# Four graph layers on eight cores: attention scores on 32x64 tiles into four PSUM banks, keys kept once, three PSUM uses moved

## The chip, the cores and the metric

The kernel runs on the 8 cores of one Trainium2 chip. Each core does an eighth of the graphs, with no exchange between cores. The metric is the device time of the slowest core in microseconds (us), the median of repeated runs.

## The reference

Four residual layers run one after the other over 128 graphs of 64 nodes with 384 features. Each is followed by a layer norm.

```
x = layernorm(x + digcn(x, adj))           # 2 inner layers
x = layernorm(x + attention_1(x, adj))     # 12 heads of 32
x = layernorm(x + attention_2(x, adj))     # 12 heads of 32, masked by adj
x = layernorm(x + relational(x, adj))      # 2 inner layers

# attention_1 (attention_2 has biases on q and k, a mask, and no last product)
q = x @ Wq.T; k = x @ Wk.T; v = x @ Wv.T + bv          # split into 12 heads of 32
scores = einsum('bqhd,bkhd->bhqk', q, k) * scale + bias
p = softmax(scores)
out = einsum('bhqk,bkhd->bqhd', p, v).reshape(b, n, h) @ Wo.T + bo
```

## The kernel before

A core holds 16 graphs as 8 pairs; a pair fills the 128 partitions with its 2 x 64 nodes. The work is a software pipeline of three stages (digcn, attention, relational), each of two layers, so 16 steps a stage; in one step of the attention stage TensorE transposes the probabilities of one pair, makes the values of a later one, the scores of another, mixes, transposes the input of the pair to come, and makes q or k for two pairs at a time. Every dense product is three fp32r matmuls per chunk (high and low parts), which is why TensorE has so much to do. A score matmul reads two heads, 64 rows of q, and streams 128 columns of keys, in which each head's keys stand in a half of the columns with zeros in the rows of the other head; ScalarE writes the keys twice, with a row mask, to build this. All eight PSUM banks are in use, and who may write a bank next is settled by semaphore waits; those and the order of the calls in each engine's body set the order of the work.

Of the kernel before, what the change touches and what calls it, by code (L numbers as in the profile page):

```python
# [6 lines left out]
def four_graph_layers(nc, x, adj, adj_t, weights, vectors, qk_bias, beta, out):  # L7
# [57 lines left out]
    with ctx:  # L65
# [73 lines left out]
        k_in = hidden_or_k[:, :].rearrange("p (b c x r n) -> p b c x r n", b=2, c=C, x=4, r=2)  # L139
        pair_rows = sb("pair_rows", [P, 2])  # L140
        k_bias_rows = sb("k_bias_rows", [P, 2, C])
# [36 lines left out]
        MIX_BANK, V_BANK = 2, 6  # L178
# [3 lines left out]
        ht_ps = bank[:, T_BANK, 0:D]  # L182
# [51 lines left out]
        k_rows_ready = semaphore("k_rows_ready")  # L234
# [106 lines left out]
        def turned(n):  # L341

            return bank[:, EARLY_T_BANK if RUN <= n < RUN + EARLY else T_BANK, 0:D]
# [58 lines left out]
        def qk_batch_at(s, item):  # L402

            return 1 - s % 2, item(2 + s % 2)

# [133 lines left out]
        def _(pe):  # L539
# [29 lines left out]
            def transpose_x(n):  # L569
                if n < PAIRS:  # L570
                    pe.wait_ge(x_loaded[n], 16)
                else:
                    pe.wait_ge(*fin_ready.upto(n - PAIRS))
                if n > 0 and turned_before(n) is not None:
                    pe.wait_ge(*xt_lo_ready.upto(turned_before(n)))
                if ht_lo_ready.has(n - 6):
                    pe.wait_ge(*ht_lo_ready.upto(n - 6))
                if n == RUN:
                    pe.wait_ge(*z_ready.upto(n - 6))
                for c in range(C):  # L580
                    last = nc.tensor.transpose(turned(n)[:, c * P:(c + 1) * P],  # L581
                                               source(n)[:, c * P:(c + 1) * P], ident[:, :])
                last.then_inc(xt_ready.sem, 1)

            def value(n, m, bk):
                if n == 1:
                    if m == 2:
                        pe.wait_ge(*value_raw[0].upto(1))
                elif n == 2:
                    pe.wait_ge(*(value_raw[m] if m < 2 else own_kept).upto(0))  # L590
                elif value_ready[m].has(n - 1):
                    read = value_raw[m] if m < 2 else own_kept
                    pe.wait_ge(*read.upto(n - 1))
                elif v_kept.has(n - 1):
                    pe.wait_ge(*v_kept.upto(n - 1))
                mat, source = m if n // PAIRS in DIGCN else 2, (xt_hi[:, n % 4], xt_lo[:, n % 4])
                token_major(bank[:, bk, 0:D], n, mat, *source).then_inc(value_ready[m].sem, 1)
# [100 lines left out]
            def features(first, m, chunks=range(C)):  # L698
                if 0 in chunks:
# [4 lines left out]
                    if m == 1:  # L704
                        pe.wait_ge(*m_out[0].upto(first + 1))
                    elif m_out[1].has(first - 1):
# [7 lines left out]
            def attention_steps():  # L714
# [9 lines left out]
                def attention_value(n):  # L724
# [7 lines left out]
                    token_major(bank[:, V_BANK, 0:D], n, 2, xt_hi[:, n % 4], xt_lo[:, n % 4]  # L732
                                ).then_inc(v_ready.sem, 1)

                def score(n):
# [4 lines left out]
                    for k in range(2):  # L740
                        if probs_t_kept[k].has(n - 1):
                            pe.wait_ge(*probs_t_kept[k].upto(n - 1))
                    for c in range(C):
                        for a in range(2):
                            rows = halves[a]
                            for g in range(2):
                                last = nc.tensor.matmul(bank[halves[g], a, c * P:(c + 1) * P],
                                                        q_in[rows, buf, c, j, halves[g]],
                                                        k_in[rows, buf, c, 2 * j + g].rearrange("p r n -> p (r n)"),
                                                        start=True, stop=True)  # L750
                            if c == C - 1:
                                last.then_inc(scores_ready[a].sem, 1)

                def mix(n):
# [4 lines left out]
                    if heads_ready.has(n - 1):  # L759
                        pe.wait_ge(*heads_ready.upto(n - 1))  # L760
                    for u in range(SUPERS):
# [14 lines left out]
                def transpose_heads(n):  # L776
                    pe.wait_ge(*heads_ready.upto(n))
                    pe.wait_ge(*xt_lo_ready.upto(n + 5))
# [5 lines left out]
                def body(s, item):  # L784
                    if item(5) is not None:
# [3 lines left out]
                    fill = item(6) is not None and item(6) // PAIRS == 3  # L789
                    if fill:  # L790
                        transpose_x(next_input(s, item))
# [6 lines left out]
                    if not fill:  # L798
                        transpose_x(next_input(s, item))
                    m, n = qk_batch_at(s, item)  # L800
                    if n is not None:
# [10 lines left out]
                        if m == 0 and ctx_summed.has(n - 1):  # L812
                            pe.wait_ge(*ctx_summed.upto(n - 1))
                        feature_major(TWO_AT[1 - m], n, m).then_inc(qk_ready[m].sem, 2)
                    if item(6) is not None and item(6) // PAIRS == 2:
                        project(item(6))
                    if item(5) is not None and item(5) // PAIRS == 2:
                        transpose_heads(item(5))
# [81 lines left out]
        def _(act):  # L900
# [122 lines left out]
            def attention_steps():  # L1023
# [17 lines left out]
                def keep_q(n):  # L1041
# [3 lines left out]
                    of = flat_bank[:, TWO_AT[1]:TWO_AT[1] + 2 * D]  # L1045
# [10 lines left out]
                def keep_k(n, r):  # L1056
# [4 lines left out]
                    act.wait_ge(k_rows_ready, 1)  # L1061
                    of = flat_bank[:, TWO_AT[0]:TWO_AT[0] + 2 * D].rearrange("p (c x n) -> p c x n", c=C, n=N)
                    if n // PAIRS == 2:
                        last = nc.scalar.activation(k_in[:, buf, :, :, r], of, ACT.Identity,
                                                    scale=pair_rows[:, r:r + 1])
                    else:
                        for c in range(C):
                            last = nc.scalar.activation(k_in[:, buf, c, :, r], of[:, c], ACT.Identity,
                                                        bias=k_bias_rows[:, r, c:c + 1],
                                                        scale=pair_rows[:, r:r + 1])  # L1070
                    last.then_inc(qk_kept[1].sem, 1)
# [8 lines left out]
                def body(s, item):  # L1080
                    if item(5) is not None:
# [5 lines left out]
                    m, n = qk_batch_at(s, item)  # L1087
                    if m == 0 and n is not None:
                        keep_k(n, 1)
# [3 lines left out]
                    take_hi(next_input(s, item))  # L1093
                    if item(4) is not None:
                        exponentials_of_heads(item(4))
                    if n is not None:
                        if m == 1:
                            keep_k(n, 0)
                        else:
                            keep_q(n)  # L1100
                    if item(5) is not None and item(5) // PAIRS == 2:
                        take_heads(item(5))
                return body

            def relational_steps():
# [27 lines left out]
                def load_roots():  # L1133

                    act.wait_ge(k_rows_ready, 1)
# [100 lines left out]
        def _(dve):  # L1236
# [303 lines left out]
            def attention_steps():  # L1540
                def keep_v(n):
# [3 lines left out]
                    if v_spread.has(n - 2):  # L1545
# [3 lines left out]
                        bank[:, V_BANK, 0:D].rearrange("p (s r d) -> p r s d", r=2, d=HD),  # L1549
# [3 lines left out]
                def keep_scores(n):  # L1553
# [3 lines left out]
                    for k, (first, end) in enumerate(BANKED):  # L1557
                        slots, count = slice(2 * first, 2 * end), 2 * (end - first)
                        dve.wait_ge(*scores_ready[k].upto(n))
                        if shifted_ready[k].has(n - 1):  # L1560
                            dve.wait_ge(*shifted_ready[k].upto(n - 1))
                        nc.vector.tensor_tensor(
                            scores[:, slots], bank[:, k, 0:count * N].rearrange("p (h j) -> p h j", j=N),
                            addend[:, b].unsqueeze(1).broadcast_to([P, count, N]), ALU.add
# [39 lines left out]
                def body(s, item):  # L1604
                    layer_begins(1, s - 3)
                    if item(3) is not None:
                        keep_v(item(3))
                    n = item(6)
                    if n is not None and n // PAIRS == 3:
                        z_statistics(n)  # L1610
                        z_aggregate(n)
                    if item(4) is not None:
# [7 lines left out]
                    take_lo(next_input(s, item))  # L1620
# [9 lines left out]
                    if n is not None and n // PAIRS == 2:  # L1630
                        z_statistics(n)
                        z_aggregate(n)
                    t = item(5)
                    if t is not None and t // PAIRS == 2:
                        dve.wait_ge(*ht_hi_ready.upto(t))
                        nc.vector.tensor_tensor(ht_lo[:, t % 2].rearrange("p c i -> p (c i)"), ht_ps,
                                                ht_hi[:, t % 2].rearrange("p c i -> p (c i)").bitcast(fp32),
                                                ALU.subtract).then_inc(ht_lo_ready.sem, 1)
# [109 lines left out]
        def _(pool):  # L1748
# [44 lines left out]
            step(nc.gpsimd.memset(pair_rows[:, :], 0.0))  # L1793
            for quarter in range(4):
                rows = slice(quarter * HD, (quarter + 1) * HD)
                step(nc.gpsimd.memset(pair_rows[rows, quarter % 2:quarter % 2 + 1], 1.0))
            def k_rows():
                pool.wait_ge(small_in, 32)
                step(nc.gpsimd.tensor_scalar(k_bias_rows[:, 0], bias_col[:, 1], pair_rows[:, 0:1], None, ALU.mult))
                nc.gpsimd.tensor_scalar(k_bias_rows[:, 1], bias_col[:, 1], pair_rows[:, 1:2], None, ALU.mult  # L1800
                                        ).then_inc(k_rows_ready, 1)
# [37 lines left out]
            def digcn_steps():  # L1839
# [8 lines left out]
                def body(s, item):  # L1848
# [16 lines left out]
                    if s == 4:  # L1865
                        k_rows()
# [198 lines left out]
```

## Time and profile before

| what | value |
|---|---|
| median of 3 runs | 367.78 us (367.23 to 368.96) |
| the profiled execution, its own time | 367.15 us |
| its span on the slowest core | 365.4 us (364.5 to 365.4 over the cores) |
| PE busy | 347.3 us, 95% of the span, 3430 matmuls |
| DVE busy | 268.5 us, 73% |
| ACT busy | 216.7 us, 59% |
| POOL busy | 190.1 us, 52% |
| granted TensorE clock, mean of a core | 0.984 to 0.989 |

PE is TensorE's matmuls, PEld its weight loads, which overlap them; DVE, ACT and POOL are VectorE, ScalarE and GpSimd. An fp32 matmul of the program that isn't a transpose leaves two records in the trace, so the 12 score matmuls of a step are 24 records. Matmuls overlap each other, so the duration of one record is longer than the distance between two.

### The profile page before, as it was taken

The numbers are of one execution on the slowest core, as the hardware profiler recorded it, in microseconds if no ns is written. First come the engines' busy times: TensorE is split into PE (matmuls) and PEld (weight loads), VectorE is DVE, ScalarE is ACT, GpSimd is POOL, SyncE is SP. The second block draws the span as 40 slices with busy tenths as digits, with TensorE's granted clock in tenths as the row PEclk, the third lists the DMA queues.
The fourth block names the chain that finished last, engine by engine and source line by source line (L and its number), as shares of the span: only waits on it lengthen the run. The fifth ranks groups of instructions, "written<-read, shape, count | busy, mean of one in ns | idle before, by whom it ended". The sixth has DMA issues, their size and how long they took to land. (4 is left out here: it accounts for less than half of the span.)

```text
span 365.4 us, 9656 instructions; the slowest of 8 cores (364.5 to 365.4 us)
## 1 busy us (share of the span) xinstructions
PE 347.3 (95%) x3430; PEld 312.9 (86%) x3430; DVE 268.5 (73%) x687; ACT 216.7 (59%) x462; POOL 190.1 (52%) x350
## 2 busy tenths in 40 slices
PE   7899999999999999999999999999999999999960
PEld 4788798898998999999999999999888989898840
DVE  2559788998997978888877777466655775565886
ACT  4655667666664474655466757684665465535365
POOL 7045636447677362444445567757733444343551
PEclk9999999999999999999999999999999999999995
DMA  7891423301202113113131311343033000000112
GB/s 186 210 289 17 105 70 79 122 13 50 69 9 69 29 28 96 27 48 91 28 92 28 92 29 27 95 111 77 28 81 81 14 4 16 16 9 9 54 51 86
DMA packets 21120, 24.07 MB, mean 66 GB/s; under 512 B 11344, under 2 KB 18000, under 8 KB 21072
## 3 DMA queue, kind: packets, MB, share of 16 engines
q1 hardware_dynamic: 21072, 23.44, 24.1%
q8 instruction: 28, 0.46, 0.5%
q14 instruction: 20, 0.16, 0.2%
HBM read 18.62 MB, written 1.57 MB: 55 GB/s over the span
## 5 line engine op out<-in xcount | busy, mean ns | idle before, releaser
L547 PE MATMUL bank<-w_hi,xt_hi 128*128 128x384 f32 x240 | 86.6, 361 | 1.5 <-DVE w_lo L1262 1.4
L547 PE MATMUL bank<-xt_hi,w_hi 128*128 128x256 f32 x288 | 83.1, 288 | 0.5 <-ACT m_kept L1127 0.5
L547 PE MATMUL bank<-w_hi,xt_lo 128*128 128x384 f32 x240 | 80.7, 336 | 0.0
L547 PE MATMUL bank<-w_lo,xt_hi 128*128 128x384 f32 x240 | 80.6, 336 | 0.0
L547 PE MATMUL bank<-xt_lo,w_hi 128*128 128x256 f32 x288 | 80.1, 278 | 0.0
L547 PE MATMUL bank<-xt_hi,w_lo 128*128 128x256 f32 x288 | 80.0, 278 | 0.0
L547 PEld LDWEIGHTS bank<-xt_hi,w_hi 128*128 128x128 f32 x288 | 54.2, 188 | 4.8 <-issue 4.4
L1845 POOL TENSOR_TENSOR attn_work<-attn_work,vec 128x384 f32<-128x384 f32 x32 | 33.1, 1054 | 41.4 <-ACT attn_work L973 41.4
L547 PEld LDWEIGHTS bank<-xt_hi,w_lo 128*128 128x128 f32 x288 | 54.3, 189 | 0.0
L547 PEld LDWEIGHTS bank<-xt_lo,w_hi 128*128 128x128 f32 x288 | 54.2, 188 | 0.0
L547 PEld LDWEIGHTS bank<-w_hi,xt_hi 128*128 128x128 f32 x240 | 45.1, 188 | 6.3 <-DVE w_lo L1262 1.7
L1247 DVE TENSOR_TENSOR xt_lo<-bank,xt_hi 128x384 fp32r<-128x384 f32 x48 | 26.6, 554 | 28.4 <-ACT whole_inputs L914 15.9
L547 PEld LDWEIGHTS bank<-w_lo,xt_hi 128*128 128x128 f32 x240 | 45.3, 189 | 0.0
L547 PEld LDWEIGHTS bank<-w_hi,xt_lo 128*128 128x128 f32 x240 | 45.1, 188 | 0.0
L973 ACT ACTIVATE attn_work<-bank 64x384 f32<-64x384 f32 x64 | 31.1, 485 | 10.4 <-PE bank L547 8.1
L1898 POOL TENSOR_TENSOR attn_work<-attn_work,top 128x384 f32<-128x384 f32 x32 | 26.6, 831 | 19.4 <-DVE top L1567 17.3
L909 ACT ACTIVATE xt_hi<-bank 128x384 fp32r<-128x384 f32 x48 | 23.5, 491 | 21.9 <-PE bank L581 20.7
L1255 DVE TENSOR_TENSOR w_lo<-w_raw,w_hi 128x384 fp32r<-128x384 f32 x48 | 27.0, 582 | 6.8 <-ACT w_hi L926 6.8
L1038 ACT ACTIVATE attn_work<-attn_work 128x384 f32<-128x384 f32 x32 | 16.8, 526 | 22.4 <-POOL attn_work L1898 22.4
L1814 POOL TENSOR_SCALAR zln<-zmv 128x1 f32<-128x1 f32 x24 | 5.9, 244 | 39.5 <-DVE zmv L1378 38.7
L949 ACT ACTIVATE normed<-z,zln 128x384 f32<-128x384 f32 x30 | 21.0, 709 | 4.5 <-POOL zln L1820 3.6
L1932 POOL TENSOR_TENSOR graph_work<-graph_work,vec 128x384 f32<-128x384 f32 x15 | 15.3, 1018 | 15.2 <-ACT graph_work L1020 15.2
(173 smaller groups left out, 733.9 us busy)
## 6 DMA issues: line engine op xcount, KB each, us to landing
w_raw<-in_weights SPq DMA_DIRECT2D x18, 576.0 KB, 4.9
v_in<-v_kept_tile SPq DMA_DIRECT2D x64, 49.5 KB, 2.0
vec<-in_vectors SPq DMA_DIRECT2D x6, 288.0 KB, 4.5
normed<-in_x SPq DMA_DIRECT2D x8, 192.0 KB, 5.4
edges<-in_adj SPq DMA_DIRECT2D x48, 32.0 KB, 2.2
out<-normed SPq DMA_DIRECT2D x8, 192.0 KB, 1.9
vec<-in_vectors SPq DMA_DIRECT2D x2, 480.0 KB, 6.9
vec<-in_vectors SPq DMA_DIRECT2D x4, 192.0 KB, 4.6
```

The costliest lines, as they stand in the source:

```text
L547: last = nc.tensor.matmul(outp, l(c), r(c), start=(c == 0 and k == 0), stop=(c == C - 1 and k == 2))
L909: nc.scalar.activation(xt_hi[:, n % 4].rearrange("p c i -> p (c i)"), turned(n), ACT.Copy).then_inc(xt_hi_ready.sem, 1)
L949: nc.scalar.activation(target(n), z_of(n), ACT.Identity, bias=zln[:, n % 2, 2:3], scale=zln[:, n % 2, 1:2]).then_inc(fin_ready.sem, 1)
L973: last = nc.scalar.activation(values[to, n % 2, g * D:(g + 1) * D], bank[halves[g], side_bank(n, m), 0:D], ACT.Copy)
L1038: nc.scalar.activation(probs[:, 2 * first:2 * end], shifted[:, 2 * first:2 * end], ACT.Exp, scale=SCALE[n // PAIRS]).then_inc(probs_ready[ ...
L1247: nc.vector.tensor_tensor(xt_lo[:, n % 4].rearrange("p c i -> p (c i)"), turned(n), xt_hi[:, n % 4].rearrange("p c i -> p (c i)").bitcast( ...
L1255: nc.vector.tensor_tensor(w_lo[:, w, c], w_raw[:, m % RAW, c], w_hi[:, w, c].bitcast(fp32), ALU.subtract).then_inc(weights_lo, 1)
L1814: nc.gpsimd.tensor_scalar(zln[:, b, 0:1], zmv[:, b, 1:2], 1e-5, None, ALU.add).then_inc(zln_step.sem, 1)
L1845: nc.gpsimd.tensor_tensor(both, both, vec[:, n // PAIRS % 2, g], ALU.add).then_inc(sides_kept[g].sem, 1)
L1898: nc.gpsimd.tensor_tensor(shifted[:, slots], scores[:, slots], top[:, n % 2, slots].unsqueeze(2).broadcast_to([P, count, N]), ALU.subtract ...
L1932: nc.gpsimd.tensor_tensor(lin_values[:, n % 2], lin_values[:, n % 2], vec[:, n // PAIRS % 2, 0], ALU.add).then_inc(lin_kept.sem, 1)
```

## The change

- Scores: a matmul takes one head, 32 rows of q, and streams 64 columns of keys. There are 24 a step in place of 12, on 32x64 tiles (four row groups, two column groups), and each row group writes a bank of its own, 0, 1, 6 and 7, in place of 0 and 1.
- Keys: ScalarE writes them once, without the row mask. The mask tiles and their semaphore go.
- q and k both go through one place in PSUM (bank 3 and half of 4); before, q had another (half of 4 and 5). The transposed heads go to bank 3 ahead of q or k, the transposed inputs to bank 2, which holds the mixed values, and the values and the projection to bank 5 (before 6).
- Order: the transposes of the heads and of the next input come first in a step on TensorE, and their copies and subtractions early on ScalarE and VectorE.

```diff
-        k_in = hidden_or_k[:, :].rearrange("p (b c x r n) -> p b c x r n", b=2, c=C, x=4, r=2)
+        k_in = hidden_or_k[:, 0:4 * D].rearrange("p (b c x n) -> p b c x n", b=2, c=C, x=4)
...
-        MIX_BANK, V_BANK = 2, 6
+        MIX_BANK, V_BANK, FIRST_V_BANK = 2, 5, 6
+        SCORE_BANKS = (0, 1, 6, 7)
+        QK_AT, HT_BANK = 3 * 512, 3
...
-            return bank[:, EARLY_T_BANK if RUN <= n < RUN + EARLY else T_BANK, 0:D]
+            return bank[:, EARLY_T_BANK if RUN <= n < RUN + EARLY else MIX_BANK if beside_mixed(n) else T_BANK, 0:D]
+        def beside_mixed(n):
+            return RUN + 4 <= n < 2 * RUN + 4
...  (transpose_x)
-                if ht_lo_ready.has(n - 6):
-                    pe.wait_ge(*ht_lo_ready.upto(n - 6))
+                if n == RUN + 4:
+                    pe.wait_ge(*own_kept.upto(RUN - 1))
+                elif beside_mixed(n) and heads_ready.has(n - 6):
+                    pe.wait_ge(*heads_ready.upto(n - 6))
+                elif n == 2 * RUN + 4:
+                    pe.wait_ge(*scores_kept[1].upto(2 * RUN - 1))
...  (score)
+                    if n == RUN:
+                        pe.wait_ge(*v_kept.upto(RUN))
+                        pe.wait_ge(*xt_lo_ready.upto(RUN + 3))
                     for c in range(C):
-                        for a in range(2):
-                            rows = halves[a]
+                        for i, to in enumerate(SCORE_BANKS):
+                            rows = slice(i * HD, (i + 1) * HD)
                             for g in range(2):
-                                last = nc.tensor.matmul(bank[halves[g], a, c * P:(c + 1) * P],
+                                last = nc.tensor.matmul(bank[halves[g], to, c * N:(c + 1) * N],
                                                         q_in[rows, buf, c, j, halves[g]],
-                                                        k_in[rows, buf, c, 2 * j + g].rearrange("p r n -> p (r n)"),
-                                                        start=True, stop=True)
-                            if c == C - 1:
-                                last.then_inc(scores_ready[a].sem, 1)
+                                                        k_in[rows, buf, c, 2 * j + g], start=True, stop=True)
+                            if c == C - 1 and i % 2:
+                                last.then_inc(scores_ready[i // 2].sem, 1)
...  (mix)
+                    if beside_mixed(n + 5):
+                        pe.wait_ge(*xt_lo_ready.upto(n + 5))
...  (TensorE, body)
+                    if item(6) is not None and item(6) // PAIRS == 2:
+                        transpose_heads(item(6), *qk_batch_earlier(s, item))
+                    transpose_x(next_input(s, item))
                     if item(5) is not None:
                         transpose_probs(item(5))
                     if item(3) is not None:
                         attention_value(item(3))
-                    fill = item(6) is not None and item(6) // PAIRS == 3
-                    if fill:
-                        transpose_x(next_input(s, item))
...
-                    if not fill:
-                        transpose_x(next_input(s, item))
...
-                        if m == 0 and ctx_summed.has(n - 1):
-                            pe.wait_ge(*ctx_summed.upto(n - 1))
-                        feature_major(TWO_AT[1 - m], n, m).then_inc(qk_ready[m].sem, 2)
+                        if item(6) is not None and item(6) // PAIRS == 2:
+                            pe.wait_ge(*ht_lo_ready.upto(item(6)))
+                        feature_major(QK_AT, n, m).then_inc(qk_ready[m].sem, 2)
                     if item(6) is not None and item(6) // PAIRS == 2:
                         project(item(6))
-                    if item(5) is not None and item(5) // PAIRS == 2:
-                        transpose_heads(item(5))
...  (ScalarE, keep_k; called once a batch, before twice, with r = 0 and r = 1)
                     if n // PAIRS == 2:
-                        last = nc.scalar.activation(k_in[:, buf, :, :, r], of, ACT.Identity,
-                                                    scale=pair_rows[:, r:r + 1])
+                        last = nc.scalar.activation(to, of, ACT.Copy)
...  (VectorE, keep_scores)
+                        two = SCORE_BANKS[2 * k]
                         nc.vector.tensor_tensor(
-                            scores[:, slots], bank[:, k, 0:count * N].rearrange("p (h j) -> p h j", j=N),
-                            addend[:, b].unsqueeze(1).broadcast_to([P, count, N]), ALU.add
+                            scores[:, slots].rearrange("p (c r) j -> p r c j", r=2),
+                            bank[:, two:two + 2, 0:C * N].rearrange("p r (c j) -> p r c j", c=C),
+                            addend[:, b].unsqueeze(1).unsqueeze(1).broadcast_to([P, 2, C, N]), ALU.add
                         ).then_inc(scores_kept[k].sem, 1)
```

## Rows read from the trace of the kernel before

**Rows 1.** Timeline of one attention step: start us, us, instruction, count
```profile
175.86 0.87 ACT L1029 ACTIVATE attn_work<-bank 128x384 f32<-128x384 f32 x2
...
177.32 0.34 PE L547 MATMUL bank<-w_hi,xt_lo 128*128 128x384 f32 x1
177.58 0.64 PEld L747 LDWEIGHTS bank<-hidden_or_k,q_in 64*64 64x64 f32 x24 [0.25 <-issue]
177.59 0.89 PE L747 MATMUL bank<-hidden_or_k,q_in 64*64 64x128 f32 x24
...
178.40 0.92 PE L764 MATMUL bank<-v_in,attn_work 128*64 128x66 f32 x24
```

**Rows 2.** Groups of TensorE instructions over the whole span, shapes kept apart
```profile
L764 PE MATMUL bank<-v_in,attn_work 128*64 128x66 f32 x384 | 14.7, 224 | 0.5 <-ACT attn_work L1029 0.5
L747 PE MATMUL bank<-hidden_or_k,q_in 64*64 64x128 f32 x384 | 14.2, 278 | 0.0
...
L838 PE MATMUL bank<-m_kept,whole_inputs 128*32 128x96 f32 x384 | 9.6, 248 | 0.0
```

More of the change, by code:

```diff
@@ L138, in four_graph_layers @@
         q_in = sb("q_in", [P, 2, C, 2, P])
-        k_in = hidden_or_k[:, :].rearrange("p (b c x r n) -> p b c x r n", b=2, c=C, x=4, r=2)
-        pair_rows = sb("pair_rows", [P, 2])
-        k_bias_rows = sb("k_bias_rows", [P, 2, C])
+        k_in = hidden_or_k[:, 0:4 * D].rearrange("p (b c x n) -> p b c x n", b=2, c=C, x=4)
         attn_work = sb("attn_work", [P, 4, HEADS * N])
@@ L176, in four_graph_layers @@
         Y_BANK = EARLY_T_BANK = 4
-        MIX_BANK, V_BANK = 2, 6
+        MIX_BANK, V_BANK, FIRST_V_BANK = 2, 5, 6
+        SCORE_BANKS = (0, 1, 6, 7)
+        QK_AT, HT_BANK = 3 * 512, 3
         TWO_AT = (3 * 512, 4 * 512 + 2 * P)
         T_BANK = 7
-        ht_ps = bank[:, T_BANK, 0:D]
+        ht_ps = bank[:, HT_BANK, 0:D]
         mixed = bank[:, MIX_BANK, 0:HEADS * VS].rearrange("p (h x) -> p h x", h=HEADS)
@@ L233, in four_graph_layers @@
         v_tiles_set = semaphore("v_tiles_set")
-        k_rows_ready = semaphore("k_rows_ready")
         xt_ready = Entry("xt_ready", ALL)
@@ L341, in turned, with value_bank @@
         def turned(n):
-            return bank[:, EARLY_T_BANK if RUN <= n < RUN + EARLY else T_BANK, 0:D]
+            return bank[:, EARLY_T_BANK if RUN <= n < RUN + EARLY else MIX_BANK if beside_mixed(n) else T_BANK, 0:D]
+        def beside_mixed(n):
+            return RUN + 4 <= n < 2 * RUN + 4
+        def value_bank(n):
+            return FIRST_V_BANK if n == RUN else V_BANK
         def turned_before(n):
@@ L404, in qk_batch_at, with qk_batch_earlier @@
             return 1 - s % 2, item(2 + s % 2)
+        def qk_batch_earlier(s, item):
+            return qk_batch_at(s - 1, lambda k: item(k + 1))
         def batch_at(s, item):
@@ L593, in value @@
                     pe.wait_ge(*read.upto(n - 1))
-                elif v_kept.has(n - 1):
-                    pe.wait_ge(*v_kept.upto(n - 1))
+                elif n == 2 * RUN:
+                    pe.wait_ge(*scores_kept[1].upto(n - 1))
                 mat, source = m if n // PAIRS in DIGCN else 2, (xt_hi[:, n % 4], xt_lo[:, n % 4])
@@ L705, in features @@
                         pe.wait_ge(*m_out[0].upto(first + 1))
+                        if v_kept.has(first - 1):
+                            pe.wait_ge(*v_kept.upto(first - 1))
                     elif m_out[1].has(first - 1):
@@ L731, in attention_value @@
                         pe.wait_ge(*z_ready.upto(n - 4))
-                    token_major(bank[:, V_BANK, 0:D], n, 2, xt_hi[:, n % 4], xt_lo[:, n % 4]
+                    if n == RUN + 1:
+                        pe.wait_ge(*ctx_summed.upto(RUN - 1))
+                    token_major(bank[:, value_bank(n), 0:D], n, 2, xt_hi[:, n % 4], xt_lo[:, n % 4]
                                 ).then_inc(v_ready.sem, 1)
@@ L774, in project, with transpose_heads @@
                                 ).then_inc(proj_ready.sem, 1)
-                def transpose_heads(n):
+                def transpose_heads(n, m, batch):
                     pe.wait_ge(*heads_ready.upto(n))
-                    pe.wait_ge(*xt_lo_ready.upto(n + 5))
+                    pe.wait_ge(*qk_kept[m].upto(batch + 1))
                     for c in range(C):
@@ L1044, in keep_q @@
                     act.wait_ge(small_in, 32)
-                    of = flat_bank[:, TWO_AT[1]:TWO_AT[1] + 2 * D]
+                    of = flat_bank[:, QK_AT:QK_AT + 2 * D]
                     to = q_in[:, n // 2 % 2].rearrange("p c j i -> p (c j i)")
@@ L1054, in keep_q, with keep_k @@
                     last.then_inc(qk_kept[0].sem, 2)
-                def keep_k(n, r):
+                def keep_k(n):
                     buf = n // 2 % 2
@@ L1060, in keep_k @@
                     act.wait_ge(*xt_ready.upto(PAIRS + PAIRS // 2 - 1 if buf == 0 else RUN - 1))
-                    act.wait_ge(k_rows_ready, 1)
-                    of = flat_bank[:, TWO_AT[0]:TWO_AT[0] + 2 * D].rearrange("p (c x n) -> p c x n", c=C, n=N)
+                    act.wait_ge(small_in, 32)
+                    of = flat_bank[:, QK_AT:QK_AT + 2 * D]
+                    to = k_in[:, buf].rearrange("p c x n -> p (c x n)")
                     if n // PAIRS == 2:
-                        last = nc.scalar.activation(k_in[:, buf, :, :, r], of, ACT.Identity,
-                                                    scale=pair_rows[:, r:r + 1])
+                        last = nc.scalar.activation(to, of, ACT.Copy)
                     else:
                         for c in range(C):
[L1068 to L1071, printed above, removed]
+                            part = slice(c * 2 * P, (c + 1) * 2 * P)
+                            last = nc.scalar.activation(to[:, part], of[:, part], ACT.Identity,
+                                                        bias=bias_col[:, 1, c:c + 1])
+                    last.then_inc(qk_kept[1].sem, 2)
                 def take_heads(n):
@@ L1080, in body @@
                 def body(s, item):
+                    if item(6) is not None and item(6) // PAIRS == 2:
+                        take_heads(item(6))
+                    late = not beside_mixed(next_input(s, item))
+                    if not late:
+                        take_hi(next_input(s, item))
                     if item(5) is not None:
@@ L1086, in body @@
                         finish(RUN - 1)
-                    m, n = qk_batch_at(s, item)
-                    if m == 0 and n is not None:
-                        keep_k(n, 1)
                     take_weights(split_at(1, s))
@@ L1092, in body @@
                         finish(item(7))
-                    take_hi(next_input(s, item))
+                    if late:
+                        take_hi(next_input(s, item))
                     if item(4) is not None:
                         exponentials_of_heads(item(4))
+                    m, n = qk_batch_at(s, item)
                     if n is not None:
[L1097 to L1102, printed above, removed]
+                        (keep_k if m else keep_q)(n)
                 return body
@@ L1133, in load_roots @@
                 def load_roots():
-                    act.wait_ge(k_rows_ready, 1)
+                    act.wait_ge(v_tiles_set, 1)
                     nc.scalar.activation(LAST_ROOT, eps[:, :], ACT.Sqrt).then_inc(roots_loaded, 1)
@@ L1548, in keep_v @@
                         v_kept_tile[:, b, :, :, 0:HD],
-                        bank[:, V_BANK, 0:D].rearrange("p (s r d) -> p r s d", r=2, d=HD),
+                        bank[:, value_bank(n), 0:D].rearrange("p (s r d) -> p r s d", r=2, d=HD),
                         layer_vector(n, 0).rearrange("p (s r d) -> p r s d", r=2, d=HD), ALU.add
@@ L1557, in keep_scores @@
                     for k, (first, end) in enumerate(BANKED):
-                        slots, count = slice(2 * first, 2 * end), 2 * (end - first)
+                        slots = slice(2 * first, 2 * end)
                         dve.wait_ge(*scores_ready[k].upto(n))
@@ L1605, in body @@
                     layer_begins(1, s - 3)
-                    if item(3) is not None:
-                        keep_v(item(3))
                     n = item(6)
+                    if n is not None and n // PAIRS == 2:
+                        dve.wait_ge(*ht_hi_ready.upto(n))
+                        nc.vector.tensor_tensor(ht_lo[:, n % 2].rearrange("p c i -> p (c i)"), ht_ps,
+                                                ht_hi[:, n % 2].rearrange("p c i -> p (c i)").bitcast(fp32),
+                                                ALU.subtract).then_inc(ht_lo_ready.sem, 1)
+                    late = not beside_mixed(next_input(s, item))
+                    if not late:
+                        take_lo(next_input(s, item))
                     if n is not None and n // PAIRS == 3:
@@ L1611, in body @@
                         z_aggregate(n)
+                    if item(3) is not None:
+                        keep_v(item(3))
                     if item(4) is not None:
@@ L1619, in body @@
                         pair_logits(2 * RUN)
-                    take_lo(next_input(s, item))
+                    if late:
+                        take_lo(next_input(s, item))
                     if item(4) is not None and item(4) // PAIRS == 2:
@@ L1629, in body @@
                                                 ).then_inc(z_ready.sem, 1)
-                    if n is not None and n // PAIRS == 2:
                         z_statistics(n)
                         z_aggregate(n)
[L1633 to L1638, printed above, removed]
                     take_weights(split_at(1, s))
@@ L1792, in _, with scale_beta @@
             step(nc.gpsimd.memset(delta_t[:, :, :], 0.0))
[L1793 to L1797, printed above, removed]
+            def scale_beta():
                 pool.wait_ge(small_in, 32)
-                step(nc.gpsimd.tensor_scalar(k_bias_rows[:, 0], bias_col[:, 1], pair_rows[:, 0:1], None, ALU.mult))
-                nc.gpsimd.tensor_scalar(k_bias_rows[:, 1], bias_col[:, 1], pair_rows[:, 1:2], None, ALU.mult
-                                        ).then_inc(k_rows_ready, 1)
                 step(nc.gpsimd.tensor_scalar(beta_scaled[:, :], beta_col[:, :], 1.0 / SCALE[3], None, ALU.mult))
@@ L1865, in body @@
                     if s == 4:
-                        k_rows()
+                        scale_beta()
                 return body
```

## The prediction

> TensorE bounds the attention stage: the value product hands over to the scores, the scores to the mixing, with a gap of 0.25 us at most, where the tile shape switches [rows 1]. What counts is therefore the length of the score burst. ScalarE's second write of the keys and its masks go too, but ScalarE is busy for 59% only, so I book nothing for them.
>
> The burst takes 0.89 us for 24 records of 278 ns, so records start (0.89 - 0.28) / 23 = 27 ns apart [rows 1, 2]. The relational products, 48 records in a burst of 9.6 / 8 = 1.2 us, start (1.20 - 0.25) / 47 = 20 ns apart with 96 columns on four tiles [rows 2]. Per column and tile both give 27 x 4 / 128 = 0.84 ns: streaming sets both, and 20 ns is no floor of issue. With 64 columns on eight tiles streaming would allow 0.84 x 64 / 8 = 6.7 ns, so 48 records need 0.32 us and a tail of some 0.22 (estimated from the 224 ns of the 66-column record), which saves 0.35 us a step, 5.6 us in 16 steps. I don't expect all of it: 48 loads and 48 matmuls must be issued. At an estimated 10 ns a record the burst is 0.69 us, which saves 0.2 us a step, 3.2 us in all.
>
> The moved transposes cost the same where they now stand. The copy of the turned probabilities comes about 1 us later on ScalarE, but it ended 0.85 us ahead of the scores [rows 1] and the two transposes put before it delay TensorE as well, so at most small waits follow. Banks change hands at both ends of the stage: plus or minus 0.5 us.
>
> The strongest way to the other side: neither shape that loads 64 columns of weights starts records faster than 27 ns; if such loads go one after the other, 48 need 1.3 us, 0.65 us a step more [rows 1, 2], and the time is 378 us; an issue floor of 20 ns would give 373 us.
>
> I predict 364.4 us, range 361.6 to 371.0; chances 0.58 faster, 0.20 the same, 0.22 slower.

## The result and the profile after

| | before | after |
|---|---|---|
| median | 367.68 us (4 runs, 367.23 to 368.96) | 370.81 us (4 runs, 370.52 to 372.81) |
| ratio after / before | | 1.0089, 95% interval 1.006 to 1.0118 |
| span of the slowest core in the profile | 365.4 us | 369.0 us |
| ScalarE busy | 216.7 us | 205.2 us |

The changed kernel is slower by 0.9%, 3.1 us; 364.4 us was forecast. From the page of the kernel after:

```profile
span 369.0 us, 10402 instructions; the slowest of 8 cores (367.2 to 369.0 us)
...
PE 347.7 (94%) x3814; PEld 314.2 (85%) x3814; DVE 267.8 (73%) x687; ACT 205.2 (56%) x446; POOL 188.9 (51%) x343
```

The score burst and its neighbours, in the group rows of the kernel after; they answer to [rows 2].

```profile
L787 PE MATMUL bank<-v_in,attn_work 128*64 128x66 f32 x384 | 14.8, 224 | 1.3 <-ACT attn_work L1048 0.8 <-DVE xt_lo L1265 0.3
...
L769 PE MATMUL bank<-hidden_or_k,q_in 32*64 32x64 f32 x768 | 12.4, 231 | 1.6 <-ACT attn_work L1048 1.5
L857 PE MATMUL bank<-m_kept,whole_inputs 128*32 128x96 f32 x384 | 9.6, 248 | 0.0
```

The scores are 768 records in place of 384, busy for 12.4 us in place of 14.2, and they now wait 1.5 us for ScalarE, which they never did before. The timeline of one step of the first attention layer, kernel after, answers to [rows 1]:

```profile
177.40 0.89 ACT L1048 ACTIVATE attn_work<-bank 128x384 f32<-128x384 f32 x2
...
178.82 0.34 PE L558 MATMUL bank<-w_hi,xt_lo 128*128 128x384 f32 x1
...
179.09 0.64 PEld L769 LDWEIGHTS bank<-hidden_or_k,q_in 32*64 32x64 f32 x48 [0.25 <-issue]
179.09 0.78 PE L769 MATMUL bank<-hidden_or_k,q_in 32*64 32x64 f32 x48
...
179.80 0.92 PE L787 MATMUL bank<-v_in,attn_work 128*64 128x66 f32 x24
```

From the start of the scores to that of the mixing (the matmuls of the turned probabilities with the values) it takes 179.80 - 179.09 = 0.71 us, 0.11 us less than the 0.82 us before (178.40 - 177.58 in [rows 1]). The copy of the probabilities ended at 178.29, 0.8 us ahead of the scores, so nothing waits in this layer. What TensorE waited for over the whole span, kernel after (instruction and releaser: us in total, times, longest):

```profile
PE bank L769 <- ACT attn_work L1048: 1.5, 4, 0.6
...
PE bank L803 <- ACT q_in L1067: 1.0, 1, 1.0
...
PE bank L787 <- ACT attn_work L1048: 0.8, 1, 0.8
...
PE bank L787 <- DVE xt_lo L1265: 0.3, 1, 0.3
```

The first two and the last are new: the scores for the turned probabilities, the first transposes of the heads for ScalarE's copy of q, and once the mixing for the low part of the input, which VectorE writes once ScalarE has copied the high part out of the same bank. The third was 0.5 us before.

The stage is regular enough to lay the two traces side by side by the start of each step's scores (us from the start of the span, same core, all from the timelines):

| stretch of the attention stage | before | after | difference |
|---|---|---|---|
| the step with the first heads' transposes | 132.14 to 140.12: 7.98 | 132.53 to 141.59: 9.06 | +1.08 |
| seven steps of the first layer | to 205.69: 65.57 | to 207.27: 65.68 | +0.11 |
| the step between the layers | to 215.38: 9.69 | to 216.59: 9.32 | -0.37 |
| five steps of the second layer | to 252.68: 37.30 | to 255.90: 39.31 | +2.01 |
| sum | 120.54 | 123.37 | +2.83 |

So what was lost stands in two places: one step at the start (1.08 us) and the second layer (2.01 us). And in the first layer, where nothing waits, the shorter scores gave nothing. The spans of the two profiled executions are 3.6 us apart; the other 0.8 us lies ahead of and behind these stretches, half on each side, and isn't explained here: the same place, 132.14 and 132.53 in this table, falls between 131.78 and 132.77 in the traces of the first four experiments.

**The first place.** Timeline of the kernel after:

```profile
137.63 0.81 ACT L1067 ACTIVATE q_in<-bank 128x768 f32<-128x768 f32 x1 [0.62 <-PE bank L558]
...
138.59 0.52 PE L803 MATMUL bank<-ident,heads 128*128 128x128 f32 x3 [1.04 <-ACT q_in L1067]
138.94 0.49 PE L596 MATMUL bank<-ident,normed 128*128 128x128 f32 x3
```

The turned heads go to bank 3, which q has just filled and ScalarE must first empty. In later steps the projection (1.58 us) stands between the two and hides this; in the first step with heads there is none, and TensorE idles for 1.04 us.

**The second place.** Timeline of the kernel after, a step of the second layer:

```profile
229.61 0.84 PE L736 MATMUL bank<-ident,attn_work 128*128 128x128 f32 x6
229.76 1.19 ACT L1071 ACTIVATE q_in<-bank,bias_col 128x256 f32<-128x256 f32 x3
...
230.83 0.49 ACT L928 ACTIVATE xt_hi<-bank 128x384 fp32r<-128x384 f32 x1
...
231.20 0.50 ACT L933 ACTIVATE whole_inputs<-bank 128x384 f32<-128x384 f32 x1
...
231.57 0.89 ACT L1048 ACTIVATE attn_work<-bank 128x384 f32<-128x384 f32 x2
...
232.60 0.77 PE L769 MATMUL bank<-hidden_or_k,q_in 32*64 32x64 f32 x48 [0.59 <-ACT attn_work L1048]
```

And the same place in the kernel before:

```profile
227.74 0.82 PE L719 MATMUL bank<-ident,attn_work 128*128 128x128 f32 x6
227.94 1.20 ACT L1052 ACTIVATE q_in<-bank,bias_col 128x256 f32<-128x256 f32 x3 [0.41 <-PE bank L547]
...
229.02 0.88 ACT L1029 ACTIVATE attn_work<-bank 128x384 f32<-128x384 f32 x2
...
229.96 0.49 PE L581 MATMUL bank<-ident,normed 128*128 128x128 f32 x3
...
230.38 0.89 PE L747 MATMUL bank<-hidden_or_k,q_in 64*64 64x128 f32 x24
230.49 0.49 ACT L909 ACTIVATE xt_hi<-bank 128x384 fp32r<-128x384 f32 x1
...
236.80 0.87 ACT L1029 ACTIVATE attn_work<-bank 128x384 f32<-128x384 f32 x2
...
237.88 0.89 PE L747 MATMUL bank<-hidden_or_k,q_in 64*64 64x128 f32 x24
```

In this layer no projection follows q or k, so ScalarE begins the step with 1.2 us of q or k. Before, the probabilities came right behind (ready at 229.90, 0.48 us ahead of the scores; a step later, where ScalarE has keys to copy, at 237.67, 0.21 us ahead), and the input was turned just ahead of the scores and copied behind them. After, one or two copies of the input come first (two for inputs of the relational stage, 0.37 us each as they follow one another), and the probabilities are ready at 232.46, when TensorE already waits.

### The profile page after: what moved, and what is told of

The parts are those of the page before. It is cut to its first block and busy times, and to the rows that moved or that the text cites. A ratio compares the mean times of both kernels' runs of the same rounds, so it can differ in the third digit from the quotient of the medians.

```text
span 369.0 us, 10402 instructions; the slowest of 8 cores (367.2 to 369.0 us)
## 1 busy us (share of the span) xinstructions
PE 347.7 (94%) x3814; PEld 314.2 (85%) x3814; DVE 267.8 (73%) x687; ACT 205.2 (56%) x446; POOL 188.9 (51%) x343
## 5 line engine op out<-in xcount | busy, mean ns | idle before, releaser
L558 PE MATMUL bank<-w_hi,xt_hi 128*128 128x384 f32 x240 | 86.7, 361 | 1.4 <-DVE w_lo L1280 1.4
L558 PE MATMUL bank<-xt_hi,w_hi 128*128 128x256 f32 x288 | 83.5, 290 | 0.7 <-ACT m_kept L1145 0.5
L558 PE MATMUL bank<-w_hi,xt_lo 128*128 128x384 f32 x240 | 80.7, 336 | 0.0
L558 PE MATMUL bank<-w_lo,xt_hi 128*128 128x384 f32 x240 | 80.5, 336 | 0.0
L558 PE MATMUL bank<-xt_lo,w_hi 128*128 128x256 f32 x288 | 80.5, 279 | 0.0
L558 PE MATMUL bank<-xt_hi,w_lo 128*128 128x256 f32 x288 | 80.4, 279 | 0.0
L558 PEld LDWEIGHTS bank<-xt_hi,w_hi 128*128 128x128 f32 x288 | 54.1, 188 | 5.7 <-issue 4.5
L558 PEld LDWEIGHTS bank<-xt_hi,w_lo 128*128 128x128 f32 x288 | 54.5, 189 | 0.0
L558 PEld LDWEIGHTS bank<-xt_lo,w_hi 128*128 128x128 f32 x288 | 54.3, 189 | 0.0
L558 PEld LDWEIGHTS bank<-w_hi,xt_hi 128*128 128x128 f32 x240 | 45.1, 188 | 5.5 <-DVE w_lo L1280 2.3
L558 PEld LDWEIGHTS bank<-w_lo,xt_hi 128*128 128x128 f32 x240 | 45.3, 189 | 0.0
L558 PEld LDWEIGHTS bank<-w_hi,xt_lo 128*128 128x128 f32 x240 | 45.1, 188 | 0.0
L1829 POOL TENSOR_SCALAR zln<-zmv 128x1 f32<-128x1 f32 x24 | 6.9, 289 | 37.5 <-DVE zmv L1396 36.7
```

The lines of the kernel that those rows point to most:

```text
L558: last = nc.tensor.matmul(outp, l(c), r(c), start=(c == 0 and k == 0), stop=(c == C - 1 and k == 2))
L1829: nc.gpsimd.tensor_scalar(zln[:, b, 0:1], zmv[:, b, 1:2], 1e-5, None, ALU.add).then_inc(zln_step.sem, 1)
```

## The experiments

Each is an edit of the changed kernel. Ratios are to the kernel before on the same chip. It took 368.06 us beside the first four and 368.64 us beside the last, against 367.68 us beside the changed kernel, so ratios and the steps of the traces compare better than the microseconds do.

### ScalarE copies the probabilities first

```diff
+                    behind = next_input(s, item) >= 2 * RUN - 1
-                    if not late:
+                    if not late and not behind:
                         take_hi(next_input(s, item))
                     if item(5) is not None:
                         keep_probs_t(item(5))
+                    if not late and behind:
+                        take_hi(next_input(s, item))
```

> The changed kernel, but from the input of the last attention pair on, ScalarE copies the turned probabilities ahead of the turned input. Theory A (the order of copies on ScalarE alone costs the second attention layer its time): the waits of 0.35 to 0.6 us ahead of the scores vanish and nothing takes their place, the steps from score to score shrink from 7.9 to 7.5 us, and the time falls by 1.5 to 2 us, to about 369 us. Theory B (the input shares the bank of the mixed values, so all its copies must be over before the mixing, whatever the order): the wait ahead of the scores vanishes, one of 0.5 to 0.9 us ahead of the mixing appears, which waits for the low part of the input (ready about 1.4 us after the probabilities), the steps stay at 7.8 to 8.1 us and the time at 370.8 us or up to 1 us above it.

Measured: 371.06 us, ratio 1.0073 (1.0049 to 1.0097). Timeline of this kernel:

```profile
238.19 0.88 ACT L1048 ACTIVATE attn_work<-bank 128x384 f32<-128x384 f32 x2
238.93 0.52 ACT L928 ACTIVATE xt_hi<-bank 128x384 fp32r<-128x384 f32 x1
239.30 0.53 ACT L933 ACTIVATE whole_inputs<-bank 128x384 f32<-128x384 f32 x1
...
239.34 0.78 PE L769 MATMUL bank<-hidden_or_k,q_in 32*64 32x64 f32 x48
239.86 0.56 DVE L1268 TENSOR_TENSOR xt_lo<-bank,xt_hi 128x384 fp32r<-128x384 f32 x1 [3.38 <-ACT whole_inputs L933]
...
240.57 0.63 PE L787 MATMUL bank<-v_in,attn_work 128*64 128x66 f32 x14 [0.45 <-DVE xt_lo L1268]
```

(The answer ends at 241 us, so the last row has 14 of the 24 records.) The wait ahead of the scores is gone, and in the three steps with the plain copy one of 0.45 to 0.5 us stands ahead of the mixing (with the one that the changed kernel has too, four waits and 1.7 us in all). The steps are 7.60, 7.75, 7.95, 7.91 and 7.96 us against 7.87, 8.14, 7.81, 7.91 and 7.58 of the changed kernel. The wait moves to the other use of the shared bank, as theory B had it: it isn't the order alone. The waits are at the lower end of what it gave or just below, and the first two steps are shorter than its 7.8 us.

### The plain copy of the input on VectorE

```diff
...  (ScalarE)
-                if n // PAIRS in GRAPH:
+                if n // PAIRS in GRAPH and not 2 * RUN <= n < 2 * RUN + 4:
...  (VectorE)
             def take_lo(n):
+                if 2 * RUN <= n < 2 * RUN + 4:
+                    dve.wait_ge(*xt_hi_ready.upto(n))
+                    nc.vector.tensor_copy(whole(n), turned(n).rearrange("p (c i) -> p c i", c=C)
+                                          ).then_inc(xt_plain_ready.sem, 1)
```

> The changed kernel, but the plain copy of the turned input, which the first four inputs of the relational stage need beside the rounded one, is made by VectorE and not by ScalarE; ScalarE's queue ahead of the turned probabilities is 0.37 us shorter in four steps. If the length of ScalarE's queue ahead of the scores sets these steps (B above, too, since VectorE is idle there), the waits of 0.59, 0.35 and 0.36 us fall to 0.2 us or less and the time by 1.0 to 1.5 us, to about 369.5 us. If something else holds the scores (the 32x64 tiles, the probabilities' transposes), nothing changes: 370.8 us.

Measured: 370.05 us, ratio 1.0061 (1.0031 to 1.009). Timeline of this kernel:

```profile
246.04 0.50 ACT L928 ACTIVATE xt_hi<-bank 128x384 fp32r<-128x384 f32 x1
246.41 0.89 ACT L1048 ACTIVATE attn_work<-bank 128x384 f32<-128x384 f32 x2
246.57 0.56 DVE L1266 COPY whole_inputs<-bank 128x384 f32<-128x384 f32 x1 [2.41 <-ACT xt_hi L928]
247.17 0.56 DVE L1269 TENSOR_TENSOR xt_lo<-bank,xt_hi 128x384 fp32r<-128x384 f32 x1
...
247.45 0.77 PE L769 MATMUL bank<-hidden_or_k,q_in 32*64 32x64 f32 x48
...
248.16 0.92 PE L787 MATMUL bank<-v_in,attn_work 128*64 128x66 f32 x24
```

The four steps that make inputs of the next stage take 7.76, 7.43, 7.53 and 7.41 us in place of 8.14, 7.81, 7.91 and 7.58: three of them by 0.38 us each, the last by 0.17. The sum is 1.3 us. The median is 0.8 us below that of the changed kernel and the ratio lower by 0.0028, 1.0 us; the intervals of the two ratios overlap, so the steps of the trace carry this point. The length of ScalarE's queue sets these steps.

### The first heads' transposes behind those of the probabilities

```diff
-                    if item(6) is not None and item(6) // PAIRS == 2:
+                    if item(6) is not None and item(6) // PAIRS == 2 and item(6) != RUN:
                         transpose_heads(item(6), *qk_batch_earlier(s, item))
                     transpose_x(next_input(s, item))
                     if item(5) is not None:
                         transpose_probs(item(5))
+                    if item(6) == RUN:
+                        transpose_heads(item(6), *qk_batch_earlier(s, item))
...
```

In the same step ScalarE's copy of the turned heads moves behind that of the turned probabilities, and VectorE takes the low part of the input before that of the heads.

> The changed kernel, but in the one step in which no projection stands between q and the heads' transposes, these come after the transposes of the input and of the probabilities on TensorE (and their copies after the others). Theory: the 1.04 us that the first heads' transposes wait for ScalarE's copy of q, which holds the bank they share, vanish up to 0.1 us; the step from score to score falls from 9.07 to 8.0 to 8.1 us, and the time by 0.9 to 1.0 us, to about 369.8 us. Rival (the wait only moves, to the scores or the products that now wait for the heads' copies behind it): the step keeps 8.8 us or more and the time 370.8 us.

Measured: 369.81 us, ratio 1.0049 (1.0026 to 1.0072). Timeline of this kernel; its step runs from scores at 132.25 to scores at 140.32, 8.07 us and no longer 9.06:

```profile
137.10 0.49 PE L596 MATMUL bank<-ident,normed 128*128 128x128 f32 x3
...
137.43 0.82 PE L736 MATMUL bank<-ident,attn_work 128*128 128x128 f32 x6
...
138.31 0.52 PE L803 MATMUL bank<-ident,heads 128*128 128x128 f32 x3
```

The wait of 1.04 us for the copy of q is gone from the list of waits; the weight loads just ahead of the heads' transposes still stand idle for 0.26 us. The step shrank by 0.99 us, as the theory had it. The median is 1.0 us below that of the changed kernel and the ratio lower by 0.004, 1.5 us; the intervals overlap, so here too the step carries the point.

### The scores back on 64x64 tiles

```diff
-                        for i, to in enumerate(SCORE_BANKS):
-                            rows = slice(i * HD, (i + 1) * HD)
+                        for a in range(2):
+                            rows = halves[a]
                             for g in range(2):
-                                last = nc.tensor.matmul(bank[halves[g], to, c * N:(c + 1) * N],
+                                last = nc.tensor.matmul(bank[halves[g], a, c * P:(c + 1) * P],
                                                         q_in[rows, buf, c, j, halves[g]],
-                                                        k_in[rows, buf, c, 2 * j + g], start=True, stop=True)
+                                                        k_in[rows, buf, c, 2 * j:2 * j + 2].rearrange("p r n -> p (r n)"),
+                                                        start=True, stop=True)
...
```

VectorE reads the scores from banks 0 and 1, as in the kernel before. The zeros that kept two heads apart are left out, so this kernel's scores are not those of the reference.

> The changed kernel with 12 score matmuls a step on 64x64 tiles and 128 columns into banks 0 and 1, as in the kernel before, and nothing else undone. The keys are still written once and without the mask, so the scores of two heads are mixed up: this part of the computation is changed, its cost is that of before. Theory: from the start of the scores to that of the mixing takes 0.82 us and not 0.71; in steps in which ScalarE holds up the scores all of it shows as well. If the query and key products, which run at 3.28 us for 27 in most steps of the changed kernel and at 3.17 in the kernel before, are slow for another reason than the tiles, they stay at 3.28 and the time rises by 1.5 to 1.8 us, to 372.4 us; if the 48 small matmuls ahead of them are the reason, they return to 3.17 in some 9 steps and the time rises by 0.6 to 0.8 us, to 371.5 us. Rival (32x64 tiles are what makes the changed kernel slow): the time falls, to 370 us or below.

Measured: 371.07 us, ratio 1.0079 (1.0051 to 1.0107): no difference from the changed kernel that the intervals show. First the kernel after, whose scores start at 179.09 in this step: the first of the 27 query and key products (L558 on w_hi, w_lo and xt), and the first matmul of the projection behind them:

```profile
180.65 0.39 PE L558 MATMUL bank<-xt_hi,w_hi 128*128 128x256 f32 x1
...
183.93 0.33 PE L558 MATMUL bank<-w_hi,inputs 128*128 128x384 f32 x1
```

and this kernel:

```profile
178.75 0.89 PE L769 MATMUL bank<-hidden_or_k,q_in 64*64 64x128 f32 x24
...
180.41 0.39 PE L558 MATMUL bank<-xt_hi,w_hi 128*128 128x256 f32 x1
...
183.61 0.34 PE L558 MATMUL bank<-w_hi,inputs 128*128 128x384 f32 x1
```

The 27 products take 183.93 - 180.65 = 3.28 us behind 48 small records and 183.61 - 180.41 = 3.20 us behind 24. A step of the first layer lasts 9.42 us here, 9.40 with the small tiles: of 0.11 us saved in the burst 0.02 are left. From the second scores of the stage to the last it is 123.96 us here and 123.37 us with the small tiles. This is the second branch of the expectation, with a smaller rise than it gave.

### Both repairs at once

The edits of the second and the third experiment together.

> The changed kernel with both edits at once: the plain copies of the first four relational inputs on VectorE, and the first heads' transposes behind those of the probabilities. If the first heads' wait (1.0 us) and the ScalarE queue ahead of the scores of the second attention layer (1.4 us as the steps show it, 1.0 by the times) are separate costs and make up most of the 3.1 us lost, they add: the step that held the first wait takes 8.1 us, the four late steps 7.8, 7.4, 7.5 and 7.4 us, and the time is 368.4 to 369.0 us, 0.5 to 1.0 us above the kernel before. If they overlap, or the loss lies elsewhere, the time stays at 369.5 us or above.

Measured: 369.47 us against 368.64 for the kernel before on this chip, ratio 1.0027 (1.0012 to 1.0043). The first heads' step takes 8.07 us, the four late ones 7.76, 7.53, 7.43 and 7.40. The ratio's interval lies wholly below that of the changed kernel (1.006 to 1.0118). The ratio fell by 0.0062, and by 0.0028 and 0.004 with each edit alone: the two costs add, and are 2.3 of the 3.1 us that were lost. The microseconds lie at the edge of the second branch (369.5 or above) and not in the 368.4 to 369.0 of the first; the distance to the kernel before, 0.83 us, and the steps are those of the first, as the kernel before was slower on this chip too. From the second scores of the stage to the last it is 255.69 - 134.50 = 121.19 us, against 123.37 with the change alone and 120.54 before.

## Why the prediction was wrong

It said: TensorE bounds the attention stage, so the shorter burst of scores shortens each of 16 steps by 0.2 us; the moved transposes bring at most small waits, and the exchange of banks at the ends of the stage plus or minus half a microsecond; 364.4 us (its own terms, 367.78 less 3.2, give 364.6). Measured were 370.81 us against 367.68 before, a ratio of 1.0089 (1.006 to 1.0118). Of the 6.4 us between forecast and result about half is a saving that came to next to nothing, and half are waits that the change added. That 370.81 lies just inside the stated range, 361.6 to 371.0, is luck: neither of the two ways to a slower kernel that were named, weight loads one after the other (378 us) and an issue floor of 20 ns (373 us), is what happened.

**The main cause: sharing PSUM banks put ScalarE's copies into TensorE's path.** To free four banks for the scores, the turned input moved into the bank of the mixed values, and the turned heads (the mixed values after division by the sums, which the projection needs) into that of q and k. Two costs came of it.

- *In the second attention layer* ScalarE starts a step with 1.2 us of q or k, and then, new, copies the turned input (0.49 us, and for inputs of the next stage 0.50 more) ahead of the turned probabilities. The scores wait for these, 0.59 us in the worst step. Five steps take 39.31 us in place of 37.30, so +2.0 us. With the second of those copies moved to VectorE, three of the four late steps shrank by 0.38 us each and the kernel took 370.05 us, a ratio of 1.0061. With the probabilities merely copied first, the scores waited no more, but the mixing waited 0.45 to 0.5 us for the input to leave the shared bank, and the time stayed, at 371.06 us (1.0073 in place of 1.0089, with intervals that overlap). Order and bank sharing are one cause: the copies of the input must end before the mixing, those of the probabilities before the scores, and there are 2.8 us of copies (1.2 + 0.37 + 0.37 + 0.9) to place. No run gave the input a bank of its own again; that the sharing is behind this is read from what the waits wait for.
- *In the first step with heads*, their transposes wait 1.04 us for ScalarE to empty the bank that q has just filled. The step takes 9.06 us in place of 7.98. With these transposes put behind those of the probabilities the step took 8.07 us and the kernel 369.81 us, a ratio of 1.0049.

With both repaired the kernel took 369.47 us against 368.64 for the kernel before on that chip, a ratio of 1.0027 (1.0012 to 1.0043): 2.3 of the 3.1 us come back. Where the last 0.8 us goes isn't shown.

The Trainium skill, page "PSUM — Partial Sum Buffer", section "PSUM bank collisions raise a hardware error", has the rule that makes a bank a lock: semaphores must keep engines apart by bank and quadrant, not by address. No run here shows such a collision; what the traces show is the price of the waits that keep the engines apart.

**Step by step.**

- *TensorE bounds the stage:* right. Before the change it had next to no gaps there, and the waits that were added came out in the time: 0.59, 0.35 and 0.36 us ahead of the scores in the second layer made their steps 0.64, 0.31 and 0.41 us longer.
- *The copy of the turned probabilities comes 1 us later on ScalarE, but it has 0.85 us of slack and TensorE comes later too, so at most small waits follow; nothing is booked for ScalarE, busy for 59% only:* this is the step that failed. The average said nothing of the moment between the probabilities' transposes and the scores, and the slack that was read, 0.85 us, is of a step of the first layer, where it held: after the change it was still 0.80 us. There q and k are copied while the projection runs. In the second layer, which has no projection, the same copy of the probabilities ended 0.48 us ahead of the scores (229.90 against 230.38) in a step with q, and 0.21 us ahead (237.67 against 237.88) in a step with k. Writing the keys once took 0.28 us off that queue in the steps with k (1.20 us in place of 1.48), less than the 0.37 or 0.74 us that the copies of the input put into it. The reasoning that TensorE would come later by as much as ScalarE does was wrong too: in the second layer only the transpose of the input moved ahead, which takes TensorE 0.33 us, and its copies take ScalarE 0.37 to 0.74.
- *Banks change hands at the ends of the stage, plus or minus 0.5 us:* too small, as one such place alone cost 1.04 us. The transposes of the heads wait on the copy of q; what hides this in the other steps, the projection, isn't there yet in the first.
- *The burst is 0.69 us long and saves 0.2 us a step, from an estimated 10 ns a record:* it is 0.78 us long, and from its start to that of the mixing it takes 0.71 us for 0.82, which saves 0.11: the term was about twice too large. Records of 231 ns start (0.78 - 0.23) / 47 = 12 ns apart. That is below the 27 ns which the strongest counter-argument feared for loads of 64 columns one after the other, and above the 6.7 ns which the prediction worked out for streaming alone.
- *The saving shows in each of 16 steps:* this step failed too. In the first layer, without any wait, seven steps took 65.68 us in place of 65.57. The query and key products behind the scores took about 3.28 us for 27 in most steps, and 3.15 to 3.19 before; the transposes of the input at their new place 0.33 us, and 0.30 before. With the scores back on 64x64 tiles, and everything else as changed (without the zeros that keep two heads apart, so with other scores at the same cost), those products took 3.19 to 3.20 us in all of the first layer's regular steps, and a step 9.42 us against 9.40. So the small tiles themselves are worth 0.02 us a step where nothing waits, and 0.6 us over the stage (123.37 us against 123.96); the kernel took 371.07 us without them, which can't be told from 370.81. They gained little, and they are not what made the kernel slower.

Why the products behind 48 small records run 3% slower is open. From the start of the first to that of the last of the 27 it takes either 3.04 to 3.08 us or 3.16 us and more. Leaving aside the step in which TensorE waits for the copy of q, it was the longer time in 8 to 11 of the stage's 14 or 15 steps in each of the five traces with 48 small records, in none of 15 in the kernel before, and in 2 of 14 in the changed kernel with 24. So the small records aren't the only thing that brings it on. It isn't one long wait, since the distance between products is longer all along the 27, at a full granted clock.

## What to carry to other kernels

A PSUM bank that two uses share is a lock, and the engine that copies out of it gets onto the path of the matmuls: before moving a tile into a shared bank, sum up, for each kind of step and the first one of its kind, the copies that the copying engine must finish between the matmul that fills the bank and the one that needs it. The slack has to be read in every layer that the code serves: here 0.85 us in the layer with a projection, and 0.48 or 0.21 us in the one without. And a saving in a short burst is only worth what the distance from step to step shows: 0.11 us in the burst was 0.02 us in the step.

## What the runs showed of the hardware

- Score matmuls on eight 32x64 tiles start 12 ns apart (two records for one fp32 matmul), against 27 ns on four 64x64 tiles with twice the columns: the burst shrinks from 0.89 to 0.78 us for half the columns per matmul and twice the instructions. The weight loads of the small tiles, 0.64 us for 48 with 0.13 us for one, lie (0.64 - 0.13) / 47 = 11 ns apart. The Trainium skill, page "TensorE: Matmul & The Clock Gate", section "Measured speedup vs the span model", gives about 4 ns per tile for the issue of packed matmuls. The distance here is three times that, and for this burst the measured 12 ns hold.
- Dense 128x128 products took 3% longer (3.28 us for 27 in place of 3.19) in most steps in which a burst of 48 small records stands ahead of them, at an unchanged granted clock of 1.00 in that stretch. This was not expected, and its mechanism isn't shown.
